# Linear-attention block: a new order of pieces on VectorE, TensorE and ScalarE

## What was changed

On VectorE the masks of a pair come ahead of the normalising of the pair before, `last_ffn` moves from the end of pair 7 to its start, and the norm pieces move to other places between pairs; in sequence 0 the first feed-forward's pieces come later. On TensorE the four up projections have value or key projections between them, and the turning of keys comes ahead of the slot's work. ScalarE evaluates one gelu of one column before the first copies. The tail has another order, and its last stores are issued from two queues.

```diff
-        late_banks = [sc[0][:], sc[1][:], mx[:], av[1]]
         tail_banks = [sc[0][:], sc[1][:], av[1], av[0]]
...
+        def ffn1_slot(turn):
+            return 1 if turn.attn > 0 else 2
...
+        SP_PARTS = [LAST_PARTS[0][0:2], LAST_PARTS[1][2:3]]
+        ACT_PARTS = [LAST_PARTS[0][2:3], LAST_PARTS[1][0:2]]
...
                 turn_k(b, 0)
                 project_v(b, 2)
-                project_v(b, 3)
                 if late:
                     mlp_up(turn, 0)
+                project_v(b, 3)
                 turn_out(b - 1, NP - 1)
-                project_v(b, 4)
                 if late:
                     mlp_up(turn, 1)
+                project_v(b, 4)
                 project_v(b, 5)
                 if late:
                     mlp_up(turn, 2)
                 project_v(b, 6)
+                project_k(b, 1)
                 if late:
                     mlp_up(turn, 3)
-                project_k(b, 1)
                 project_v(b, 7)
                 keys_values(b, 0)
...
-                elif p == 1 and turn.front is not None:
+                elif p == ffn1_slot(turn) and turn.front is not None:
                     sign_ffn(turn, "ffn1")
...
-                if p == 0 and turn.front is not None:
+                if p == ffn1_slot(turn) - 1 and turn.front is not None:
                     turn_rows(turn, "ffn1_T", "ffn1", turn.front)
...
                 for p in range(NP):
-                    slot_a(turn, p)
+                    if p == 0 or p == NP - 1:
+                        slot_a(turn, p)
                     if p + 1 < NP:
                         turn_k(b, p + 1)
+                    if 0 < p < NP - 1:
+                        slot_a(turn, p)
+                    if p + 1 < NP:
                         project_q(b, p + 1)
                     if p + 2 < NP:
                         project_k(b, p + 2)
...
             def late_up(f):
                 if f == 2:
+                    pe.wait_ge(out_rows_set, B * NP)
+                elif f == 3:
+                    pe.wait_ge(tail_oT_set, 2)
+                up_passes(tail_banks[f], f, u_lo_set, B - 1).then_inc(late_up_filled, 1)
+            def late_down(f):
+                if f == 0:
                     pe.wait_ge(mx_drained, tail.mx("mlp_T"))
-                elif f == 3:
-                    pe.wait_ge(out_rows_set, B * NP)
-                up_passes(late_banks[f], f, u_lo_set, B - 1).then_inc(late_up_filled, 1)
+                pe.wait_ge(late_gelu_set, f + 1)
+                for c in range(NC):
+                    last = pe.matmul(mx[:, c * P:(c + 1) * P], geluT[:, f, c * P:(c + 1) * P], wf2_sb[:, f, :],
+                                     start=(f == 0 and c == 0), stop=(f == NF - 1), skip_group_check=True)
                 if f == NF - 1:
-                    pe.wait_ge(tail_uT_set, 2)
-                up_passes(tail_banks[f], f, tail_u_lo_set, 2).then_inc(tail_up_filled, 1)
-            pe.wait_ge(tail_y_set, 2)
-            for f in range(NF):
+                    last.then_inc(mx_filled, 1)
+            def tail_up_high(f):
+                w = slice(f * P, (f + 1) * P)
+                pe.matmul(tail_banks[f], wf1_hi[:, w], u_hi[:], start=True, stop=False)
+                pe.matmul(tail_banks[f], wf1_lo[:, w], u_hi[:], start=False, stop=False)
+            def tail_up_low(f):
+                pe.matmul(tail_banks[f], wf1_hi[:, f * P:(f + 1) * P], u_lo[:], start=False, stop=True) \
+                    .then_inc(tail_up_filled, 1)
+            def tail_down(f):
                 pe.wait_ge(tail_gelu_set, f + 1)
                 for g in range(2):
                     for c in range(NH):
...
                                          start=(f == 0 and c == 0), stop=(f == NF - 1), skip_group_check=True)
                     if f == NF - 1:
                         last.then_inc(tail_wf2_filled, 1)
+            tail_out_projection(0)
+            tail_out_projection(1)
+            turn_out(B - 1, NP - 2)
+            turn_rows(tail, "mlp_T", "ln2", B - 2)
+            tail_out_projection(2)
+            tail_out_projection(3)
+            earlier_chunks(B - 1, NP - 1)
+            attend(B - 1, NP - 1)
+            tail_out_projection(4)
+            tail_out_projection(5)
+            pe.wait_ge(out_rows_set, B * NP)
+            pe.wait_ge(oT_set, (B - 1) * NP + NP - 1)
+            for g in range(2):
+                for c in range(NH):
+                    last = pe.transpose((ks[:], av[0])[g][:, c * P:(c + 1) * P], o_rows[:, g * NH + c, :], ident[:])
+                last.then_inc(tail_out_turned, 1)
+            tail_out_projection(6)
+            tail_out_projection(7)
+            for f in range(NF):
+                late_up(f)
+            late_down(0)
+            late_down(1)
+            pe.wait_ge(late_gelu_set, NF)
+            for g in range(2):
+                pe.wait_ge(rows_set["ln2"], (B - 1) * NC + (g + 1) * NH)
+                turned_half((ks[:], av[0])[g], tail_rows["ln2"], g).then_inc(tail_ln2_turned, 1)
+            late_down(2)
+            late_down(3)
+            pe.wait_ge(tail_u_hi_set, 2)
+            tail_up_high(0)
+            tail_up_high(1)
+            pe.wait_ge(tail_u_lo_set, 2)
+            tail_up_low(0)
+            tail_up_low(1)
+            tail_up_high(2)
+            tail_up_low(2)
+            pe.wait_ge(tail_uT_set, 2)
+            tail_up_high(3)
+            tail_up_low(3)
+            pe.wait_ge(tail_y_set, 2)
+            tail_down(0)
+            tail_down(1)
+            tail_down(2)
             turn_rows(tail, "ffn2_T", "ffn2", B - 2)
+            tail_down(3)
             sign_ffn(tail, "ffn2")
             for g in range(2):
                 pe.wait_ge(rows_set["ffn2"], (B - 1) * NC + (g + 1) * NH)
                 turned_half((ks[:], av[0])[g], tail_rows["ffn2"], g).then_inc(tail_rows_turned, 1)
-            for g in range(2):
                 pe.wait_ge(tail_xT_set, g + 1)
                 sign_ffn_half(sc[g], tail_xT, g).then_inc(tail_ffn_filled, 1)
...
+            def gelu_table():
+                act.activation(gelu_of_one[:], neg_half[:, 0:1], ACT.Gelu)
...
                         mlp_input(turn)
+                        gelu_table()
                     copy_v(b, 0)
...
+            for g in range(2):
+                act.wait_ge(tail_out_set, g + 1)
+                for dram, sbuf in ACT_PARTS[g]:
+                    act.dma_start(dram, sbuf).then_inc(tail_x3_stored, 16)
...
                 phi(b, 0, "k")
                 if b > 0:
                     normalise_out(b - 1, NP - 1)
-                phi(b, 0, "q")
                 if late is not None:
                     mlp_low_half(turn)
-                if a is not None:
+                phi(b, 0, "q")
+                if a is not None and b > 0:
                     dve.wait_ge(x_loaded, a * 48)
                     statistics("ffn1", a + 2, x_rows)
                 for i in range(V_ACT, 6):
                     copy_v(b, i)
-                if a is not None:
+                if a is not None and b > 0:
                     normalise("ffn1", a + 2, x_rows, rows["ffn1"])
                 copy_v(b, 6)
                 copy_v(b, 7)
                 phi(b, 1, "k")
                 states(b, 0)
+                if b == 0:
+                    dve.wait_ge(x_loaded, a * 48)
+                    statistics("ffn1", a + 2, x_rows)
                 for p in range(NP):
-                    if p == 2 and late is not None:
-                        normalise("ffn2", late + 1, x2, rows["ffn2"])
-                    elif p == 3 and a is not None:
-                        normalise("ln1", a + 2, x1_all[:, a, :], rows["ln1"])
-                    elif p == 4 and a is not None:
-                        normalise("in", a + 2, x1_all[:, a, :], y0_all[:, a, :])
-                    elif p == 6 and c is not None:
-                        ln2_statistics(turn)
-                    elif p == 7 and c is not None:
-                        normalise("ln2", c + 1, y1, rows["ln2"])
                     if p == 0 and late is not None:
                         mlp_residual(turn)
-                    elif p == 1 and a is not None:
+                    elif p == ffn1_slot(turn) and a is not None:
                         first_ffn(turn)
                     elif p == 5 and c is not None:
                         attention_residual(turn)
-                    elif p == 3 and b == 0:
-                        dve.wait_ge(wf1_hi_set, 1)
-                        dve.tensor_tensor(wf1_lo[:], wf1_raw, wf1_hi[:].bitcast(F32), ALU.subtract) \
-                            .then_inc(wf1_lo_set, 1)
+                    elif p == 7 and late is not None:
+                        last_ffn(turn)
                     if p + 1 < NP:
                         phi(b, p + 1, "q")
+                    if p == 5 and c is not None:
+                        ln2_statistics(turn)
                     if p + 2 < NP:
                         phi(b, p + 2, "k")
```

(62 more changed lines are left out.)

## The program it belongs to

```python
x = x + 0.5 * ffn(layernorm(x))                    # ffn: x @ sign(weight).T
z = layernorm(x)
h = layernorm(z) * g1 + b1
Q, K = elu(h @ Wq) + 1, elu(h @ Wk) + 1            # 16 heads of 64
V = h @ Wv
num = Q . cumsum(K V);  den = max(Q . cumsum(K), 1e-6)
y = z + (num / den) @ Wo
x = x + y + gelu((layernorm(y) * g2 + b2) @ Wf1) @ Wf2
x = x + 0.5 * ffn(layernorm(x))
```

## Baseline

| what | value |
|---|---|
| time, median of 3 | 575.98 us (575.74 to 576.10) |
| profiled execution: its own time / its span | 576.14 us / 574.4 us |
| TensorE matmul busy | 533.5 us, 93% |
| TensorE weight load busy | 448.8 us, 78% |
| VectorE busy | 400.2 us, 70% |
| ScalarE busy | 295.8 us, 51% |
| GpSimd busy | 76.4 us, 13% |
| chain that ended last | PE 78%, DVE 13%, ACT 4%, issue 3% |
| matmul busy in the stretch 0 to 30 us | 16.0 us |
| matmul busy in the stretch 30 to 540 us | 492.0 us |
| matmul busy in the stretch 540 to 575 us | 25.5 us |

### One profiled run, no edit

One profiled execution on the slowest core, in us unless ns is written; L12 is line 12 of the kernel. 1 busy time (PEld: TensorE's weight loads), 2 busy tenths in 40 slices (PEclk: granted clock), 3 DMA queues, 4 the chain that ended last, 5 costly groups with the idle time before them and its releaser, 6 DMA issues.

```text
span 574.4 us, 19511 instructions
## 1 busy us (share of the span) xinstructions
PE 533.5 (93%) x8545; PEld 448.8 (78%) x8545; DVE 400.2 (70%) x1100; ACT 295.8 (51%) x570; POOL 76.4 (13%) x113
## 2 busy tenths in 40 slices
PE   2799899989999999998999989999999989999994
PEld 1578778878888868887788877888688877888883
DVE  5768676686677766777687775778767785667644
ACT  3556555455545465455655555445664456455160
POOL 4220002011120112001130102201112010100131
PEclk9989999998999999999999999999999999999998
DMA  6000000000000000000000000000000000000001
GB/s 203 22 2 21 3 1 12 12 2 3 2 21 2 2 22 1 21 2 21 1 2 21 5 19 1 21 2 4 19 2 2 4 2 19 1 3 4 21 1 37
DMA packets 12004, 8.13 MB, mean 14 GB/s; under 512 B 1552, under 2 KB 11408, under 8 KB 11920
## 3 DMA queue, kind: packets, MB, share of 16 engines
q1 hardware_dynamic: 7696, 4.92, 3.0%
q10 hardware_dynamic: 4224, 1.97, 1.2%
HBM read 4.79 MB, written 2.10 MB: 12 GB/s over the span
## 4 chain that ended last, share of the span: by engine, by line
PE 78%; DVE 13%; ACT 4%; issue 3%; POOL 1%; DMA 1%; SPq 0%; POOLq 0%; DVEq 0%
PE avs L598 12%; PE mx L389 10%; PE sc L564 9%; PE pr_k L431 8%; PE pr_q L431 7%; PE mx L414 4%; PE avs L581 4%; DVE probs L965 4%; PE pr_k L529 3%; PE ks L546 3%; PE sc L431 3%; PE ks L522 3%; PE avs L431 2%; PE mx L372 2%; PE mx L397 2%
## 5 line engine op out<-in xcount | busy, mean ns | idle before, releaser
L965 DVE TENSOR_TENSOR probs<-sc,causal 128x512 f32<-128x512 f32 x128 | 82.0, 682 | 0.0
L598 PE MATMUL avs<-v_aug,probs 128*64 128x65 f32 x2048 | 74.4, 226 | 0.0
L949 DVE SCALAR_TENSOR_TENSOR kT<-e_k,r_k 128x512 f32<-128x512 f32 x64 | 44.2, 690 | 41.9 <-ACT r_k L785 41.9
L598 PEld LDWEIGHTS avs<-v_aug,probs 128*64 128x64 f32 x2048 | 65.5, 139 | 4.4
L564 PE MATMUL sc<-qT,kT 64*64 64x128 f32 (+1 forms) x2048 | 60.2, 255 | 6.8 <-DVE probs L965 6.2
L803 ACT ACTIVATE k_rows<-pr_k 128x384 f32<-128x384 f32 x64 | 31.4, 491 | 65.1 <-PE pr_k L529 65.1
L564 PEld LDWEIGHTS sc<-qT,kT 64*64 64x64 f32 x2048 | 50.2, 135 | 17.6 <-issue 13.9
L389 PE MATMUL mx<-wo_sb,oT 128*128 128x128 f32 x448 | 62.0, 281 | 0.0
L809 ACT ACTIVATE state<-ks 128x65 f32<-128x65 f32 x64 | 14.5, 227 | 82.4 <-PE ks L546 82.3
L389 PEld LDWEIGHTS mx<-wo_sb,oT 128*128 128x128 f32 x448 | 54.4, 191 | 3.1 <-DVE x_all L985 1.1
L784 ACT ACTIVATE e_k<-pr_k 128x512 f32<-128x512 f32 x64 | 38.1, 596 | 28.5 <-PE pr_k L431 28.4
(11 more groups left out here) (180 smaller groups left out, 1045.8 us busy)
## 6 DMA issues: line engine op xcount, KB each, us to landing
x_in<-in_L_attn_x ACTq DMA_DIRECT2D x15, 64.0 KB, 2.1
x_in<-in_L_attn_x ACTq DMA_DIRECT2D x7, 128.0 KB
out<-x SPq DMA_DIRECT2D x7, 128.0 KB, 1.8
out<-x SPq DMA_DIRECT2D x14, 64.0 KB, 2.1
w_raw<-in_L_attn_Wv SPq DMA_DIRECT2D x1, 512.0 KB, 3.9
w_raw<-in_L_attn_Wk SPq DMA_DIRECT2D x1, 512.0 KB, 4.5
w_raw<-in_L_attn_Wq SPq DMA_DIRECT2D x1, 512.0 KB, 5.3
wo_sb<-in_L_attn_Wo SPq DMA_DIRECT2D x1, 512.0 KB, 6.9
```

Source lines behind the costliest of these rows:

```text
L598: last = pe.matmul(av_rows[r, e, c, 0:HEAD + 1], probs[:, p % 2, e, c, r], v_aug[:, c, p, e, 0:HEAD + 1], start=False, stop=(c == NC - 1), ...
L949: dve.scalar_tensor_tensor(to[:, p % 3, :], e[:], 1.0, r[:], ALU.min, ALU.add).then_inc(phi_set, 1)
L965: dve.tensor_tensor(probs[:, p % 2, e, :, :].rearrange("p (m n) t -> p m n t", n=2), sc[e][:].rearrange("p (m n t) -> p m n t", n=2, t=P), ...
```

## Expected

TensorE was taken to bound the kernel. The terms 4.5 + 3.5 + 0.5 + 2.4 + 1 + 1 gave 12.9 us, less 2 us: a gain of 11 us, so 565 us, range 558.5 to 570.5.

## Timing with the edit

Run time went down by 3.5%.

| | before | after |
|---|---|---|
| time, median of 4 | 575.86 us (575.54 to 576.10) | 555.56 us (555.15 to 555.71) |
| span of the profiled execution | 574.4 us | 553.8 us |

The ratio is 0.9647, with a 95% interval of 0.963 to 0.9663.

What follows compares the result with a forecast made beforehand.

Steps and rivals of the forecast that it cites:

- 2 us held back for new waits: Taken off the 12.9 us sum because VectorE's normalising comes behind the masks and later output rows may make new waits.
- TensorE bounds the kernel, and only its stalls can be won: Between 30 and 540 us matmuls are busy 492 of 510 us; only TensorE's waits and hidden short stalls can be won.
- The part on short stalls hidden in its busy time: Up projections and key projections have short stalls counted as busy; smaller terms, 2.4 us and 1 us.
- The wait for `last_ffn`, 4.5 us: At sequence boundaries the MLP's transposes wait 5.6 us in six waits; `last_ffn` at pair 7's start returns 4.5 us.
- The masks ahead, 3.5 us, and 0.5 us for the states: Masking in VectorE's idle time wins 3.5 of 6.2 us of scores' waits; of 3.6 us for states, 0.5 us.
- the strongest way to be slower: Output rows of 64 pairs come later behind the masks; at 0.25 us a pair 16 us, for 580 us; slower 0.05.
- Turned keys ahead of the slot's work, 1 us: A key projection waits for the turned rows with 0.31 us of idle weight load; the keys save another 1 us.
- Up projections apart and the gelu table early, 2.4 us: Some 24 up projections, spaced by other matmuls, save about 0.1 us each, 2.4 us with the early table load.
- The tail and the stores, 1 us net; the head, nothing: In the tail, the gelu wait, part of `u_lo` and two store queues, less transposes put ahead: 1 us net.

## Looking back

### Why the prediction was wrong: the right waits, priced from the wrong column

The main cause of the 20.3 us is that TensorE, which bounds the kernel, got rid of three kinds of stall that came back from sequence to sequence: the wait for `last_ffn` at the boundary between two sequences, the stalls of the up projections there, and the stall of the key projection in each pair. The seven boundaries went from 167.6 to 155.6 us (12.0 us, 1.5 us of which is clock) and the pairs of sequences 1 to 7 from 297.8 to 293.5 us (4.3 us). Another 6.6 us came from the two ends of the span, and 2.3 us was given back in sequence 0. What failed in the prediction is the sum: it took its terms from the idle times that the profile lists, at a part of each, and where a part was undone or moved by itself it was worth more: 7.0 us for 4.5, 5.0 us for 2.4, 5.1 us for 1, and 6.6 us for 1 at the ends. The one term that came out smaller, 4 us for the masks and states with 2 us held back for new waits, turned into a loss; alone it would have left the kernel slower than forecast, not faster. The values do not add up exactly, since two parts answer to one wait and the granted clock differs between runs.

**TensorE bounds the kernel, and only its stalls can be won.** Right. All engines did the same work, and TensorE's matmuls are still busy for 94% of the span. The part on short stalls hidden in its busy time was right too, and they were the larger share.

**The wait for `last_ffn`, 4.5 us.** Right in its mechanism and too small. Moved alone in the kernel before, it gained 7.0 us; with the masks behind as well as `last_ffn` late, the changed kernel lost 7.3 us against masks behind alone. The wait list gave 1.0 us for each of six waits, but from start to start each of five boundaries lost 1.2 us, and the tail of the changed kernel 1.3 us, a part of it clock. The chain was output rows, both masks, `last_ffn`, MLP's transposes. What the prediction missed is that the masks ahead cut the same chain: with them ahead and `last_ffn` late the kernel took 554.9 us, no more than the change.

**The masks ahead, 3.5 us, and 0.5 us for the states.** This step failed in its sign. The waits of the scores for the masks did go, as said. But the states, and with them the transposes of output rows, now stand behind the masks: 3.6 us of listed waits became 13.0 us. Against the changed kernel with the masks back behind, the step from pair 5 to 6 is 0.9 us longer in seven sequences (0.5 us in the last) and three steps of sequence 0 are 0.4 us longer, together more than the 0.7 us that each of eight steps from pair 6 to 7 gained: 2.2 us in the pairs, and 0.24 us more in most boundaries. In time it was 553.9 us instead of 555.6 us; the two were not run side by side, and by the ratios to the kernel before the difference is 0.6 us with overlapping intervals, so the sign rests on the steps. The masks ahead also had something for them that nobody priced: the profiles of all four kernels with the masks behind have a stretch of half clock in the second sequence, worth 1.5 us, and those with the masks ahead do not. The prediction named this as the strongest way to be slower, but took off only 2 us for it, and put the delay in every pair; in the pairs with output projections ahead of the transposes it costs nothing.

**Turned keys ahead of the slot's work, 1 us.** The term that was mis-sized most. With the order put back, the kernel lost 5.4 us, of which 5.1 us lies in the pairs of sequences 1 to 7: 0.2 us in each of 28 steps, less a little that the step from pair 5 to 6 gave back. The prediction saw one gap of 0.31 us ahead of the key projection's weight load and took less than a tenth of it for each pair. The norm pieces, which moved in the same pairs, were not undone by themselves; with the turned keys put back, the steps from pair 1 to 5 stand where they stood in the kernel before, which leaves nothing there for the norm pieces.

**Up projections apart and the gelu table early, 2.4 us.** Right in kind, half in size: 0.84 us in each of six boundaries, 5.0 us. In the kernel before, three up projections of a boundary stalled, the first of them by 0.33 us and the others by 0.26 us each from start to start, which is the 0.84 us; the prediction took 0.1 us for each of four. The order needs the early table. The table alone, in the old order, leaves 0.50 us of the stall in each boundary (557.8 us in all). The new order with the table late loses 1.0 us a boundary against the changed kernel (562.4 us in all), more than the 0.84 us that both parts together gained, since the second up projection then waits 0.78 us for a gelu behind a load of 1.28 us.

**The tail and the stores, 1 us net; the head, nothing.** Together they were 6.6 us. (The 0.61 and 0.44 us that the prediction names as waits are durations of a gelu and of a subtraction on the chain; the listed wait for that gelu is 0.7 us.) Behind the last matmul's start 6.2 us became 3.5 us. The second queue is only 0.5 us of that, by the kernel that issues all last stores from SyncE. The rest goes with the order of the tail: before, SyncE issued the stores of the sequence before until 569.06 us, and the first half of the last one, ready at 568.16 us, queued behind them with the other half; after, that half was issued 1.4 us ahead of the second one. This rest was read from the two traces and not undone by itself. For issuing from several queues the Trainium skill, page "Trainium Kernel Development and Optimization", section "Key Constraints", states that it saves only the sequencer's issue time. The runs agree: with one queue the last issue ended 1.5 us behind the last addition, with two 1.0 us, and the end came 0.5 us sooner. In the head 3.0 us went. The first feed-forward's pieces no longer stand ahead of the keys of pair 1 on VectorE, so the gap ahead of the transposes of these keys went from 3.1 to 1.45 us from start to start, and with the pieces put back it was 3.1 us again. Behind the gap there is no half clock any more, and four transposes of these pieces moved past the first scores; this last part only moved into the pairs of sequence 0. Those took 2.3 us more, 1.0 us of it from the moved pieces and 1.4 us from the masks.

**The clock was left out of the sum.** The page of before shows it in two slices with an 8 ahead of the tail. Half clock under the projections of the head and under one pair at 129 us cost about 3 us by estimate: 1.5 us was read for the second stretch against the same matmuls at full clock, and in the first, of the same length, matmuls of 512 columns went out every 0.43 us instead of every 0.23 us. These 3 us lie within the head and the boundaries above. The profile of the changed kernel has no such stretch ahead of its last matmul. The first one came back, at 29.65 us, with the sequence-0 pieces put back, behind the wait of 2.5 us, and all three kernels with that wait have it while the seven without do not; so it goes with that wait. The second one, at 126 to 129 us, is in the profiles of the four kernels with the masks behind and in none of those with the masks ahead. In the 3.0 us ahead of it TensorE of the kernel before was busy for 1.10 us, with waits of 1.3 and 0.6 us. But at 66.6 us the same waits left it as idle (1.10 of 3.0 us), and the clock stayed at 2.4 GHz. Why it falls in one place and not in the other stays open.

### What to carry to other kernels

Price a stall of a pipelined engine by the distance from one start to the next, against the same instructions where nothing waits; here the three forecasts from listed waits and single gaps that held in their direction were between a fifth and two thirds of what came back. When an operation is put ahead of others on an engine, look at who waits for those others: the masks ahead took away one wait and made a larger one, and the wait for `last_ffn`, which they also cut, was already gone by another part of the change. Before adding two terms, ask whether both cut the same chain, because either one may be worth all of it; and before counting one alone, ask whether it needs another, as the new order of up projections did the early table.

### What the runs showed of the hardware

The same kernel ran at 553.43 us with a mean granted clock of 1.00 and at 555.43 us with 0.993 (`last_ffn` late, masks ahead), and the kernel before at 573.03 to 575.96 us with 0.985 to 0.997. So 2 us of a difference between two kernels here can be the clock, and stretches of 3.41 us at 1.2 GHz are long enough to be seen one by one. In the kernel before, TensorE was busy 0.45 us between 27 and 30 us, ahead of the first stretch, and 1.45 us between 126 and 129 us, ahead of the second (1.10 us in the 3.0 us up to its start at 129.35 us). The changed kernel was busy 1.73 us between 126 and 129 us and kept 2.4 GHz. The kernel before also kept it at 66.6 to 69.6 us, where it was busy for no more than 1.10 us. The two answers for 126 to 129 us, before and after:

```profile
126.00:129.00 3.00, 1.45 (x32) 1.07 (x28) 2.41 (x7) 0.47 (x2) 0.93 (x1) 1.00 0.00 0
```

```profile
126.00:129.00 3.00, 1.73 (x58) 1.43 (x57) 2.90 (x10) 0.82 (x2) 0.00 (x0) 1.00 0.00 0
```
